# Bias of q, k and v: added by VectorE, or by a TensorE product of two bias lanes with a matrix of ones

## The chip, the core and the metric

The kernel runs on one core of a Trainium2 chip. The core has TensorE (matrix products into PSUM, eight banks), VectorE, ScalarE, GpSimd and SyncE, which here only issues DMAs. The metric is the device time of one execution in microseconds: the kernel as it was took 702.33 us in the median of three runs (701.91 to 702.37). In the rows of the profile the engines are called PE, PEld (TensorE's loads of weights), DVE (VectorE), ACT (ScalarE), POOL (GpSimd) and SP (SyncE); a q behind the name is the engine's issue of DMAs.

## The reference

The program is two pre-norm blocks over x of 2048 rows (tokens) by 256 columns, in float32. Each block is a mixer and a feed-forward part, each behind a layer norm and with its result added to x. The change lies in the first mixer:

```python
q = (x @ Wq + bq).reshape(B, L, GROUPS, HPG, HEAD_DIM)        # 4 groups, 8 heads each, 8 wide
kv = (x @ Wkv + bkv).reshape(B, L, GROUPS, 2, HEAD_DIM)
k, v = (kv[:, :, :, 0], kv[:, :, :, 1])
scores = jnp.einsum('blghd,blgd->blgh', q, k)[..., None] / math.sqrt(HEAD_DIM)
attn = jax.nn.softmax(scores, axis=-1)
out = attn * v[:, :, :, None, :]
```

Here x is the normalised x, Wq is 256x256 and Wkv 256x64. The softmax runs over a last axis of one element. After it come a mixture of eight experts (two for each row, and a shared one), a Mamba-like scan, and a gated feed-forward part with a Hadamard transform of its hidden rows.

## The kernel before

The program is written by hand, engine by engine: each engine's function lists its instructions in the order in which it issues them, and semaphores are the only links between them. Nothing reorders work; what stands first in an engine's list goes first.

Rows are in 16 tiles of 128, four tiles to a chunk of 512 rows (`TPC`, `NC` = 4 chunks). X stays on the chip. Products run in float32r, each as three of them (`mm3`, L395 to L399): the operands are split into a rounded high part and a rest, and high by high, high by low and low by high are summed in a PSUM bank.

The attention goes by chunks c = 0 to 3:

- SyncE loads X in four pieces, the constants K (an identity among them), Wq and Wkv, then the biases, each row of 256 and 64 copied to all 128 partitions of `bias_qkv` (L1042 to L1049), and then the weights of later stages.
- VectorE computes mean and variance of a chunk (`moments_of_x`, L1354 to L1364), ScalarE its root, VectorE the normalised rows xhat (`norm_scale`, L1377). TensorE turns xhat over by products with the identity (L1687), ScalarE copies the result rounded to xTh (L1186), VectorE subtracts for xTl (`dve_rest`, L1399).
- ScalarE rounds the staged weights (`split_high`, L382), GpSimd subtracts for the rest (`split_low`, L389).
- TensorE computes q, k and v of a tile into one bank of 128 x 320: two halves of the depth by three products, six products a tile, 24 a chunk (`qkv`, L1696). Banks 4 to 7 take turns, so a tile waits for the copy of the tile four before. ScalarE copies the bank to `qc` and `kvc` (L1200, L1201).
- VectorE adds the bias to `kvc` and `qc` of the whole chunk (L1414, L1415), multiplies q by k into `prod` (L1418), sums over each head (L1420), takes the maximum and subtracts it (L1422, L1424); ScalarE takes the exponential (L1193, behind the load of its table the first time), VectorE sums, inverts and multiplies (`attend`, L1430 to L1435). GpSimd multiplies by v (L1113) and adds to X (L1116).

The order on VectorE from chunk 0's scores on is: scores(0), xTl of chunk 2, scores(1), xTl of chunk 3, attend(0), scores(2), attend(1), scores(3), moments of the new X of chunk 0, attend(2), moments of chunk 1, normalised rows of chunk 0, and so on. On TensorE it is: turn over 0 and 1, q k v of 0, turn over 2, q k v of 1, turn over 3, q k v of 2 and of 3, and then, after a long pause, the turning over of the second norm. ScalarE copies q, k and v of chunk 2 ahead of the first exponential. GpSimd's list is: rest of Wq and Wkv, of the router's weights, attended(0) (L1113, L1116), rest of the shared expert's weights (L389, 128x1408), attended(1), attended(2), rest of more weights, attended(3).

Of the kernel before, what the change touches and what calls it, by code (L numbers as in the profile page):

```python
# [5 lines left out]
ALU = mybir.AluOpType  # L6
# [7 lines left out]
P = 128  # L14
# [31 lines left out]
def build_program(nc, x, consts, wq, bq, wkv, bkv, gate_t, w_gu_t, w_down_t, sw_gu_t, sw_down_t, w_in, conv_w,  # L46
# [4 lines left out]
    with ExitStack() as ctx:  # L51
        def sem(name):
            return ctx.enter_context(nc.semaphore(name))

        def sb(name, shape, dt=F32, where=ctx):
            return where.enter_context(nc.sbuf_tensor(name, shape, dt))
# [68 lines left out]
        def attention_region(r):  # L125
            return (sb("wqh", [P, KT, DM + KV], F32R, r), sb("wql", [P, KT, DM + KV], F32R, r),
                    sb("bias_qkv", [P, DM + KV], F32, r), attention_rows(r, 0))

# [8 lines left out]
        def attention_rest(r):  # L137
            return attention_rows(r, 1)

# [19 lines left out]

        rows1 = region(attention_rest, 2 * E * DM * 4)  # L160
        qc, kvc, att = zip(rows0, rows1)
# [97 lines left out]
        s_qkv, s_qkvb, s_prod, s_score = sem("qkv_in_psum"), sem("qkv_copied"), sem("qk_products"), sem("scores")  # L259
        s_biased = sem("qkv_biased")  # L260
        s_shift, s_exp, s_att, s_value, s_x1 = (sem("scores_shifted"), sem("scores_exp"), sem("attention_step"), sem("weighted_value"),
# [779 lines left out]
        def _(sp):  # L1041
            sp.dma_start(X[:, 0:TPC, :], x_t[:, 0:TPC, :]).then_inc(s_xld[0], 16)  # L1042
            sp.dma_start(K[:], consts.rearrange("p (i n) -> p i n", i=5)).then_inc(s_const, 16)
            stage_weights(sp, 0)
            for c in range(1, NC):
                sp.dma_start(X[:, c * TPC:(c + 1) * TPC, :], x_t[:, c * TPC:(c + 1) * TPC, :]).then_inc(s_xld[c], 16)
            sp.dma_start(bias_qkv[:, 0:DM], bc(bq.rearrange("(o n) -> o n", o=1), [P, DM])).then_inc(s_bias, 16)
            sp.dma_start(bias_qkv[:, DM:], bc(bkv.rearrange("(o n) -> o n", o=1), [P, KV])).then_inc(s_bias, 16)
            stage_weights(sp, 1)  # L1049
# [139 lines left out]
        def _(act):  # L1189
# [12 lines left out]

            norm_sqrt(act, 0)
            norm_sqrt(act, 1)
            norm_high(act, 0)
# [197 lines left out]
        def _(dve):  # L1403
# [3 lines left out]
            def scores(c):  # L1407

                (score, top, shift, _, _, _), (key, _) = attention_of(c)
                dve.wait_ge(s_qkvb, TPC * (c + 1))  # L1410
                if c == 0:
                    dve.wait_ge(s_bias, 32)
                q_rows, kv_rows = qc[c % 2][:], kvc[c][:]
                v.tensor_tensor(kv_rows, kv_rows, bc(bias_qkv[:, DM:].rearrange("p (o n) -> p o n", o=1), [P, TPC, KV]), ALU.add)  # L1414
                v.tensor_tensor(q_rows, q_rows, bc(bias_qkv[:, 0:DM].rearrange("p (o n) -> p o n", o=1), [P, TPC, DM]),  # L1415
                                ALU.add).then_inc(s_biased, 1)
                dve.wait_ge(s_biased, c + 1)
                v.tensor_tensor(heads_of(prod[c][:]), heads_of(qc[c % 2][:]), key, ALU.mult).then_inc(s_prod, 1)  # L1418
# [26 lines left out]

            moments_of_x(0)
            moments_of_x(1)
            norm_scale(dve, 0)
# [243 lines left out]
        def _(pe):  # L1692
# [3 lines left out]
            def qkv(c):  # L1696
                wait_split(pe, 0)
                pe.wait_ge(s_xTl, KT * (c + 1))
                for i in range(TPC):
                    t, cols = c * TPC + i, slice(i * P, (i + 1) * P)  # L1700
                    need(pe, s_qkvb, t - 3)
                    rows = qkv_bank(t)[:, 0:DM + KV]
                    for k in range(KT):
                        last = mm3(rows, xTh[:, c, k, cols], xTl[:, c, k, cols], wqh[:, k, :], wql[:, k, :], k == 0, k == KT - 1)
                    last.then_inc(s_qkv, 1)
# [208 lines left out]
```

## Time and profile before

| | us |
|---|---|
| median of three runs | 702.33 |
| the profiled execution | 699.69 |
| its span, first to last instruction | 697.7 |
| TensorE busy | 563.2 |
| VectorE busy | 473.0 |
| ScalarE busy | 291.4 |
| GpSimd busy | 232.1 |
| the attention, from the first statistics to those of the new X of chunk 1 | 4.12 to 59.31 |

The span is that of one execution taken by the hardware profiler. Busy times count only the instructions themselves; starts are in microseconds from the span's start. A bracket at the end of a row is the idle time of the engine just before the instruction, and what ended it. VectorE's rows can overlap by about a tenth of a microsecond at their ends.

### The profile page before, as it was taken

How to read it: one execution, taken by the hardware profiler on the slowest of the kernel's cores; microseconds unless marked ns; L12 is line 12 of the kernel's file. 1: busy time of each engine (PE TensorE's matmuls, PEld its weight loads, DVE VectorE, ACT ScalarE, POOL GpSimd, SP SyncE). 2: the span in 40 equal slices, each digit the busy share in tenths (PEclk: the TensorE clock that was granted, in tenths of full speed). 3: DMA queues.
4: the chain of work that ended last, by engine and by line, in shares of the span. 5: the costliest groups of instructions: out<-in, count | busy, mean ns of one | idle time of the engine just before them, and what ended most of it. 6: DMA issues, size and time to landing. Idle time of an engine off the chain costs nothing. (4 is left out here: it accounts for less than half of the span.)

```text
span 697.7 us, 9749 instructions
## 1 busy us (share of the span) xinstructions
PE 563.2 (81%) x3095; PEld 450.4 (65%) x3096; DVE 473.0 (68%) x934; ACT 291.4 (42%) x634; POOL 232.1 (33%) x182
## 2 busy tenths in 40 slices
PE   2721766999999987888976799999961798999997
PEld 1720345788887866666764366777640576989897
DVE  6999988544443555987866699999969744534341
ACT  2542341444544434577666244444441243323220
POOL 1075104433330540531000888888639100000000
PEclk9965787999999999899999899999985699999999
DMA  8200600333332310211001000000110000000001
GB/s 317 78 1 30 175 1 30 107 92 104 99 96 96 131 54 8 61 31 31 1 0 45 16 0 2 0 0 0 60 60 0 1 0 1 1 31 0 31 1 61
DMA packets 22640, 32.39 MB, mean 46 GB/s; under 512 B 3856, under 2 KB 18672, under 8 KB 22608
## 3 DMA queue, kind: packets, MB, share of 16 engines
q1 hardware_dynamic: 13584, 17.55, 7.5%
q0 software_dynamic: 3408, 9.31, 4.8%
q10 hardware_dynamic: 5616, 5.11, 2.1%
q8 instruction: 19, 0.31, 0.2%
q14 instruction: 13, 0.11, 0.1%
HBM read 22.66 MB, written 9.31 MB: 46 GB/s over the span
## 5 line engine op out<-in xcount | busy, mean ns | idle before, releaser
L1133 POOL DMA_INDIRECT gx<-normed_rows,row_i x39 | 39.4, 1010 | 95.3 <-PE bank L1799 52.4
L1687 PE MATMUL bank<-K,xhat 128*128 128x128 f32 x128 | 25.1, 334 | 54.9 <-DVE xhat L1377 54.9
L397 PE MATMUL bank<-xTh,w1h 128*128 128x512 f32 x128 | 53.5, 418 | 15.6 <-DVE xTl L1399 15.6
L1141 POOL DMA_INDIRECT xs<-slots_out,slot_i x32 | 36.9, 1152 | 74.1 <-DVE X L729 43.2
L994 DVE TENSOR_TENSOR h_act<-h_act,bank 128x512 f32<-128x512 f32 x32 | 22.0, 688 | 54.3 <-ACT h_act L954 54.3
L1687 PEld LDWEIGHTS bank<-K,xhat 128*128 128x128 f32 x128 | 18.2, 164 | 61.7 <-issue 52.9
L703 POOL TENSOR_TENSOR R<-K,dts 128x1024 f32<-128x1024 f32 x16 | 31.2, 1947 | 67.5 <-DVE dts L819 67.5
L954 ACT ACTIVATE h_act<-bank 128x512 f32<-128x512 f32 x32 | 19.1, 598 | 78.8 <-PE bank L399 78.8
L398 PE MATMUL bank<-xTl,w1h 128*128 128x512 f32 x128 | 51.8, 404 | 0.0
L399 PE MATMUL bank<-xTh,w1l 128*128 128x512 f32 x128 | 51.5, 402 | 0.0
L752 DVE SCALAR_TENSOR_TENSOR cv<-xin,cw,cv 128x512 f32<-128x512 f32 x48 | 35.6, 744 | 15.0 <-ACT cv L577 14.9
L397 PEld LDWEIGHTS bank<-xTh,w1h 128*128 128x128 f32 x128 | 25.1, 196 | 22.2 <-issue 12.9
L523 PEld LDWEIGHTS bank<-xdt,Mt 128*128 128x128 f32 x256 | 30.8, 192 | 10.4 <-issue 8.2
L399 PE MATMUL bank<-w2h,hl 128*128 128x256 f32 x128 | 36.3, 283 | 0.0
L398 PE MATMUL bank<-w2l,hh 128*128 128x256 f32 x128 | 36.3, 283 | 0.0
L397 PE MATMUL bank<-w2h,hh 128*128 128x256 f32 x128 | 36.3, 283 | 0.0
L1634 DVE TENSOR_TENSOR gxl<-bank,gxh 128x256 fp32r<-128x256 f32 x39 | 16.5, 424 | 28.9 <-ACT gxh L1289 28.9
L515 PE MATMUL bank<-R,K 128*128 128x512 f32 x64 | 32.0, 625 | 0.8 <-POOL R L703 0.8
L523 PE MATMUL bank<-xdt,Mt 128*128 128x64 f32 x256 | 30.6, 273 | 2.5 <-DVE ya L872 2.5
L397 PE MATMUL bank<-guh,gxh 128*128 x78 | 28.7, 368 | 4.7 <-issue 3.2
L1377 DVE TENSOR_SCALAR xhat<-X,mv,rstd 128x256 f32<-128x256 f32 x64 | 31.0, 531 | 0.5
L844 DVE TENSOR_TENSOR Mt<-Em,CBm 128x1024 f32<-128x1024 f32 x16 | 26.3, 1643 | 6.9 <-ACT Em L674 5.2
(281 smaller groups left out, 1840.3 us busy)
## 6 DMA issues: line engine op xcount, KB each, us to landing
slots_out<-yo ACTq DMA_DIRECT2D x39, 128.0 KB, 1.7
gul<-in_w_gu_t SPq DMA_DIRECT2D x4, 704.0 KB, 9.3
X<-in_x SPq DMA_DIRECT2D x4, 512.0 KB, 5.8
normed_rows<-xhat SPq DMA_DIRECT2D x4, 512.0 KB, 3.6
stage<-in_w_t SPq DMA_DIRECT2D x4, 512.0 KB, 3.4
out<-X SPq DMA_DIRECT2D x4, 512.0 KB, 2.9
stage<-in_w_in SPq DMA_DIRECT2D x2, 644.0 KB, 5.4
d1l<-in_w_down_t SPq DMA_DIRECT2D x2, 512.0 KB, 6.0
```

The lines of the kernel that those rows point to most:

```text
L397: nc.tensor.matmul(o, ah, bh, start=first, stop=False)
L398: nc.tensor.matmul(o, ah, bl, start=False, stop=False)
L399: return nc.tensor.matmul(o, al, bh, start=False, stop=last)
L515: last = nc.tensor.matmul(banks[1 + i][:], after, R[b][:, half_, :].rearrange("p h l -> p (h l)"), start=True, stop=True)
L523: last = nc.tensor.matmul(banks[3][:, h * HP:(h + 1) * HP], Mt[b][:, h, :], xdt[b][:, h, :], start=True, stop=True)
L703: g.tensor_tensor(R[b][:], bc(tri.rearrange("p (o l) -> p o l", o=1), full), bc(dts[:, 2, one, :].rearrange("p o h -> p h o"), full), ALU. ...
L752: v.scalar_tensor_tensor(cv[n % 3][:], xin[n % 3][:, k:k + CH], cw[:, m, k:k + 1], cv[n % 3][:], ALU.mult, ALU.add).then_inc(s_conv, 1)
L844: nc.vector.tensor_tensor(Mt[b][:], Em[:], bc(CBm[b][:].rearrange("p (o l) -> p o l", o=1), [P, NH, P]), ALU.mult).then_inc(s_Mt, 1)
L1133: g.indirect_dma_start(gx[j % 4][:], None, xn_dram, bass.IndirectOffsetOnAxis(row_i[:, j:j + 1], 0)).then_inc(s_gx[j % 4], 16)
L1141: g.indirect_dma_start(got[t % 4][:, k, :], None, ys_dram, bass.IndirectOffsetOnAxis(slot_i[:, k, t:t + 1], 0)).then_inc(s_got[t % 4], 16)
L1377: nc.vector.tensor_scalar(xhat[:, t, :], X[:, t, :], mv[:, t, 0:1], rstd[:, t:t + 1], ALU.subtract, ALU.mult).then_inc(s_xhat, 1)
L1687: last = nc.tensor.transpose(norm_bank(n, k)[:, i * P:(i + 1) * P], xhat[:, c * TPC + i, k * P:(k + 1) * P], ident)
```

## The change

The two biases are no longer added by VectorE. For each tile, a product of 128 x 320 is issued ahead of the six: its left operand is a matrix of ones (`ones_r`, 128x128), its right one `bias_r[:, 1]`, 128 rows deep, with the rounded bias in row 0, the rest of the bias in row 1 and zeros in the others. It begins the bank's sum (start=True), and the six products add to it. So ScalarE's copies already hold the bias, and VectorE's two additions and their semaphore go.

The operand is prepared once: ScalarE rounds the bias of all partitions (L1205 of the new file); VectorE makes a column `sign` with 1 in row 0, -1 in row 1 and 0 elsewhere from two columns of the identity, the bias of row 1 alone, a float32r copy of the ones, and from these the operand, high * sign + bias of row 1. These four stand between the moments of chunks 0 and 1, ScalarE's rounding between its first two roots, and the loads of the biases come ahead of those of X for chunks 1 to 3. TensorE waits for the operand ahead of each chunk's q, k and v.

```diff
@@ -124,7 +124,7 @@
 
         def attention_region(r):
             return (sb("wqh", [P, KT, DM + KV], F32R, r), sb("wql", [P, KT, DM + KV], F32R, r),
-                    sb("bias_qkv", [P, DM + KV], F32, r), attention_rows(r, 0))
+                    sb("bias_qkv", [P, 2, DM + KV], F32, r), attention_rows(r, 0))
 
         def attention_rows(r, i):
 
@@ -135,7 +135,7 @@
             return [sb(f"prod{c}", [P, TPC, DM], F32, r) for c in range(NC)]
 
         def attention_rest(r):
-            return attention_rows(r, 1)
+            return attention_rows(r, 1), sb("bias_r", [P, 2, DM + KV], F32R, r), sb("ones_r", [P, P], F32R, r), sb("sign", [P, 1], F32, r)
 
         def shared_region(r):
             return ([sb(f"s_act{i}", [P, CH], F32, r) for i in range(3)],
@@ -157,7 +157,7 @@
         d1h = sb("d1h", [P, E, DM], F32R, moe)
         d1l = sb("d1l", [P, E, DM], F32R, moe)
 
-        rows1 = region(attention_rest, 2 * E * DM * 4)
+        rows1, bias_r, ones_r, sign = region(attention_rest, 2 * E * DM * 4)
         qc, kvc, att = zip(rows0, rows1)
         kvc = kvc[0] + kvc[1]
         d2h = sb("d2h", [P, E, DM], F32R, moe)
@@ -257,7 +257,7 @@
         s_rstd, s_xhat, s_xT = sem("rstd"), sem("xhat_ready"), sem("xT_in_psum")
         s_xTh, s_xTl = sem("xT_high"), sem("xT_low")
         s_qkv, s_qkvb, s_prod, s_score = sem("qkv_in_psum"), sem("qkv_copied"), sem("qk_products"), sem("scores")
-        s_biased = sem("qkv_biased")
+        s_bhigh, s_bsplit = sem("bias_high"), sem("bias_split")
         s_shift, s_exp, s_att, s_value, s_x1 = (sem("scores_shifted"), sem("scores_exp"), sem("attention_step"), sem("weighted_value"),
                                                    sem("x_after_attention"))
         s_lT, s_lcopy, s_logit, s_lshift, s_lexp, s_route = sem("logits_by_expert"), sem("logits_copied"), sem("logits"), sem("logits_shifted"), sem("logits_exp"), sem("route_step")
@@ -1042,10 +1042,10 @@
             sp.dma_start(X[:, 0:TPC, :], x_t[:, 0:TPC, :]).then_inc(s_xld[0], 16)
             sp.dma_start(K[:], consts.rearrange("p (i n) -> p i n", i=5)).then_inc(s_const, 16)
             stage_weights(sp, 0)
+            sp.dma_start(bias_qkv[:, 0, 0:DM], bc(bq.rearrange("(o n) -> o n", o=1), [P, DM])).then_inc(s_bias, 16)
+            sp.dma_start(bias_qkv[:, 0, DM:], bc(bkv.rearrange("(o n) -> o n", o=1), [P, KV])).then_inc(s_bias, 16)
             for c in range(1, NC):
                 sp.dma_start(X[:, c * TPC:(c + 1) * TPC, :], x_t[:, c * TPC:(c + 1) * TPC, :]).then_inc(s_xld[c], 16)
-            sp.dma_start(bias_qkv[:, 0:DM], bc(bq.rearrange("(o n) -> o n", o=1), [P, DM])).then_inc(s_bias, 16)
-            sp.dma_start(bias_qkv[:, DM:], bc(bkv.rearrange("(o n) -> o n", o=1), [P, KV])).then_inc(s_bias, 16)
             stage_weights(sp, 1)
             for i in range(4):
                 place(sp, i)
@@ -1201,6 +1201,8 @@
                     a(kvc[c][:, i, :], qkv_bank(t)[:, DM:DM + KV], ACT.Copy).then_inc(s_qkvb, 1)
 
             norm_sqrt(act, 0)
+            act.wait_ge(s_bias, 32)
+            a(bias_r[:, 0, :], bias_qkv[:, 0, :], ACT.Copy).then_inc(s_bhigh, 1)
             norm_sqrt(act, 1)
             norm_high(act, 0)
             split_high(act, 0)
@@ -1408,13 +1410,6 @@
 
                 (score, top, shift, _, _, _), (key, _) = attention_of(c)
                 dve.wait_ge(s_qkvb, TPC * (c + 1))
-                if c == 0:
-                    dve.wait_ge(s_bias, 32)
-                q_rows, kv_rows = qc[c % 2][:], kvc[c][:]
-                v.tensor_tensor(kv_rows, kv_rows, bc(bias_qkv[:, DM:].rearrange("p (o n) -> p o n", o=1), [P, TPC, KV]), ALU.add)
-                v.tensor_tensor(q_rows, q_rows, bc(bias_qkv[:, 0:DM].rearrange("p (o n) -> p o n", o=1), [P, TPC, DM]),
-                                ALU.add).then_inc(s_biased, 1)
-                dve.wait_ge(s_biased, c + 1)
                 v.tensor_tensor(heads_of(prod[c][:]), heads_of(qc[c % 2][:]), key, ALU.mult).then_inc(s_prod, 1)
                 dve.wait_ge(s_prod, c + 1)
                 v.tensor_reduce(score, prod[c][:].rearrange("p t (n d) -> p (t n) d", d=HD), AX_X, ALU.add).then_inc(s_score, 1)
@@ -1444,6 +1439,14 @@
 
 
             moments_of_x(0)
+            dve.wait_ge(s_const, 16)
+            dve.wait_ge(s_set, 1)
+            dve.wait_ge(s_bhigh, 1)
+            v.tensor_tensor(sign[:], ident[:, 0:1], ident[:, 1:2], ALU.subtract).then_inc(s_bsplit, 1)
+            v.tensor_scalar(bias_qkv[:, 1, :], bias_qkv[:, 0, :], ident[:, 1:2], None, ALU.mult).then_inc(s_bsplit, 1)
+            v.tensor_copy(ones_r[:], ones[:])
+            dve.wait_ge(s_bsplit, 2)
+            v.scalar_tensor_tensor(bias_r[:, 1, :], bias_r[:, 0, :].bitcast(F32), sign[:], bias_qkv[:, 1, :], ALU.mult, ALU.add).then_inc(s_bsplit, 1)
             moments_of_x(1)
             norm_scale(dve, 0)
             moments_of_x(2)
@@ -1695,13 +1698,15 @@
 
             def qkv(c):
                 wait_split(pe, 0)
+                pe.wait_ge(s_bsplit, 3)
                 pe.wait_ge(s_xTl, KT * (c + 1))
                 for i in range(TPC):
                     t, cols = c * TPC + i, slice(i * P, (i + 1) * P)
                     need(pe, s_qkvb, t - 3)
                     rows = qkv_bank(t)[:, 0:DM + KV]
+                    mm(rows, ones_r[:], bias_r[:, 1, :], start=True, stop=False)
                     for k in range(KT):
-                        last = mm3(rows, xTh[:, c, k, cols], xTl[:, c, k, cols], wqh[:, k, :], wql[:, k, :], k == 0, k == KT - 1)
+                        last = mm3(rows, xTh[:, c, k, cols], xTl[:, c, k, cols], wqh[:, k, :], wql[:, k, :], False, k == KT - 1)
                     last.then_inc(s_qkv, 1)
 
             def router(c):
```

In the front of the program, SyncE's list of loads, as one piece of the difference:

```order
 L362 DMA stage<-in_wq 128x2x256
 L362 DMA stage<-in_wkv 128x2x64
-L1046 DMA X<-in_x 128x4x256 x3
-L1047 DMA bias_qkv<-in_bq 128x256
-L1048 DMA bias_qkv<-in_bkv 128x64
+L1045 DMA bias_qkv<-in_bq 128x256
+L1046 DMA bias_qkv<-in_bkv 128x64
+L1048 DMA X<-in_x 128x4x256 x3
 L362 DMA stage<-in_gate_t 128x2x8
 L326 DMA gul<-in_w_gu_t 128x1408 x4
```

The two bias loads have moved ahead of the three of X.

VectorE, in the front, after the change (names: `stats`, `mv`, `var` are the norm's statistics, `rstd` and `xhat` its scale and rows):

```order
L1356 BN_STATS stats<-X 128x6 x4
L1361 BN_AGGR mv<-stats 128x2 x4
L1366 TENSOR_SCALAR var<-mv 128x4
L1445 TENSOR_TENSOR sign<-K 128x1
L1446 TENSOR_SCALAR bias_qkv<-bias_qkv,K 128x320
L1447 CAST ones_r<-ones 128x128
L1449 SCALAR_TENSOR_TENSOR bias_r<-bias_r,sign,bias_qkv 128x320
L1356 BN_STATS stats<-X 128x6 x4
```

Four instructions stand between the statistics of chunk 0 and of chunk 1; before, the second BN_STATS followed the first TENSOR_SCALAR at once.

VectorE, from the attention step of chunk 0 to the scores of chunk 2, before (`att` holds scores and weights, `prod` the products of q and k):

```order
L1430 TENSOR_REDUCE att<-att 128x128
L1432 RECIPROCAL att<-att 128x128
L1435 TENSOR_TENSOR att<-att 128x128
L1414 TENSOR_TENSOR kvc<-kvc,bias_qkv 128x256
L1415 TENSOR_TENSOR qc<-qc,bias_qkv 128x1024
L1418 TENSOR_TENSOR prod<-qc,kvc 128x1024
L1420 TENSOR_REDUCE att<-prod 128x128
L1422 TENSOR_REDUCE att<-att 128x128
L1424 TENSOR_TENSOR att<-att 128x128
```

and after:

```order
L1425 TENSOR_REDUCE att<-att 128x128
L1427 RECIPROCAL att<-att 128x128
L1430 TENSOR_TENSOR att<-att 128x128
L1413 TENSOR_TENSOR prod<-qc,kvc 128x1024
L1415 TENSOR_REDUCE att<-prod 128x128
L1417 TENSOR_REDUCE att<-att 128x128
L1419 TENSOR_TENSOR att<-att 128x128
```

The product of q and k now follows the weights of chunk 0 directly; the same pair of rows is gone in the other three chunks.

TensorE, the first two tiles of q, k and v of chunk 0, after the change:

```order
L1690 MATMUL bank<-K,xhat 128x128 x16
L1707 MATMUL bank<-bias_r,ones_r 128x320
L397 MATMUL bank<-wqh,xTh 128x320
L398 MATMUL bank<-wql,xTh 128x320
L399 MATMUL bank<-wqh,xTl 128x320
L397 MATMUL bank<-wqh,xTh 128x320
L398 MATMUL bank<-wql,xTh 128x320
L399 MATMUL bank<-wqh,xTl 128x320
L1707 MATMUL bank<-bias_r,ones_r 128x320
L397 MATMUL bank<-wqh,xTh 128x320
```

One product of the bias operand and the ones stands ahead of each tile's six; before, a tile's six followed those of the tile before.

## Rows read from the trace of the kernel before

**Rows 1.** Busy time by stretch: PE, PEld, DVE, ACT, POOL, granted clock, DMA, GB/s.

```profile
8.00:59.30 51.30, 23.59 (x128) 21.24 (x128) 49.94 (x97) 24.67 (x60) 16.64 (x8) 0.81 0.26 96
19.00:36.00 17.00, 13.09 (x92) 12.64 (x90) 16.44 (x29) 10.93 (x33) 0.22 (x1) 1.00 0.15 51
36.10:39.60 3.50, 3.50 (x16) 3.50 (x15) 3.46 (x4) 1.39 (x7) 2.97 (x2) 0.52 0.01 2
```

**Rows 2.** Instructions in time: start, length, engine, line, names, [idle before].

```profile
8.11 1.41 DVE L1354 BATCH_NORM_STATS2 stats<-X 128x6 f32<-128x256 f32 x4 [2.10 <-DMA X<-in_x]
```

**Rows 3.** VectorE and GpSimd in time, chunks 0 to 2, same columns.

```profile
34.87 0.29 DVE L1430 TENSOR_REDUCE att<-att 128x128 f32<-128x128 f32 x1 [0.22 <-ACT att L1193]
...
36.39 0.42 DVE L1414 TENSOR_TENSOR kvc<-kvc,bias_qkv 128x256 f32<-128x256 f32 x1
...
36.55 2.07 POOL L1113 TENSOR_TENSOR prod<-att,kvc 128x1024 f32<-128x1024 f32 x1 [8.30 <-DVE att L1435]
...
36.72 2.98 DVE L1415 TENSOR_TENSOR qc<-qc,bias_qkv 128x1024 f32<-128x1024 f32 x1
...
38.70 3.22 POOL L1116 TENSOR_TENSOR X<-X,prod 128x1024 f32<-128x1024 f32 x1
...
39.74 3.27 DVE L1418 TENSOR_TENSOR prod<-qc,kvc 128x1024 f32<-128x1024 f32 x1
...
41.88 4.14 POOL L389 TENSOR_TENSOR sgul<-stage,sguh 128x1408 fp32r<-128x1408 f32 x1
...
44.61 1.56 DVE L1424 TENSOR_TENSOR att<-att 128x128 f32<-128x128 f32 x1
...
59.31 1.40 DVE L1354 BATCH_NORM_STATS2 stats<-X 128x6 f32<-128x256 f32 x4
```

**Rows 4.** VectorE in time, the first three instructions of the scores of chunk 0.

```profile
22.91 0.42 DVE L1414 TENSOR_TENSOR kvc<-kvc,bias_qkv 128x256 f32<-128x256 f32 x1
23.25 1.22 DVE L1415 TENSOR_TENSOR qc<-qc,bias_qkv 128x1024 f32<-128x1024 f32 x1
24.50 1.22 DVE L1418 TENSOR_TENSOR prod<-qc,kvc 128x1024 f32<-128x1024 f32 x1
```

**Rows 5.** SyncE in time, the issues of the two bias loads.

```profile
4.39 1.31 SPq L1047 DMA_DIRECT2D bias_qkv<-in_bq  x1
...
5.74 0.44 SPq L1048 DMA_DIRECT2D bias_qkv<-in_bkv  x1
```

**Rows 6.** DMA issues: out<-in, engine, count, KB each, us from issue to landing.

```profile
bias_qkv<-in_bq SPq DMA_DIRECT2D x1, 128.0 KB, 7.2
...
bias_qkv<-in_bkv SPq DMA_DIRECT2D x1, 32.0 KB, 6.5
```

**Rows 7.** Loads of X1 to X3 by line: ns min/median/max, first and last start.

```profile
L1046 SPq DMA_DIRECT2D X<-in_x x3: 469/507/537, 2.7 to 3.8; - x3
...
DMA to landing us min/median/max: 5.3/6.3/7.2
```

**Rows 8.** ScalarE in time: two copies from PSUM, the exponential's table.

```profile
22.15 0.22 ACT L1201 ACTIVATE kvc<-bank 128x64 f32<-128x64 f32 x1
...
26.26 0.38 ACT L1200 ACTIVATE qc<-bank 128x256 f32<-128x256 f32 x1 [0.38 <-PE bank L399]
...
33.23 1.28 ACT L1193 ACT_TABLE_LOAD   x1
```

**Rows 9.** TensorE in time, products of q, k, v in chunks 0, 2, 3.

```profile
17.56 0.47 PE L398 MATMUL bank<-wql,xTh 128*128 128x320 f32 x1
...
17.83 0.47 PE L399 MATMUL bank<-wqh,xTl 128*128 128x320 f32 x1
...
28.93 0.38 PE L397 MATMUL bank<-wqh,xTh 128*128 128x320 f32 x1 [1.83 <-POOL gtl L389]
...
32.37 0.31 PE L399 MATMUL bank<-wqh,xTl 128*128 128x320 f32 x1
...
34.75 0.39 PE L397 MATMUL bank<-wqh,xTh 128*128 128x320 f32 x1 [2.07 <-issue]
```

## The prediction

> **What bounds the kernel now.** I read the busy time by stretch first, then the front in order of time, then the four attention chunks engine by engine. From 8 to 59 us VectorE hardly stops, it is busy 49.94 of 51.30 us [rows 1], and its only long wait is 2.10 us for the second quarter of X just before [rows 2]. TensorE is busy for less than half of it. So until about 59 us the end of a chunk is set by VectorE, and by what VectorE itself waits for. Nothing later in the kernel is tied to absolute time: the routing and the experts start when VectorE has normalised the rows after attention, so a microsecond gained by 59 us should arrive at the end.
>
> The second thing to see is in [rows 3]. The addition to q takes 1.22 us in chunk 0 [rows 4] and 2.98 us in chunk 2. Look at the ends, not the lengths: GpSimd's product began at 36.55 and ended at 38.62, VectorE's q addition ended at 39.70, one plain addition later. GpSimd's addition to X began at 38.70, but ended at 41.92, some 2.2 us after VectorE's instruction was through. The product of q and k, issued at 39.74, ended at 43.01, again one plain 1.1 us after that. GpSimd's next (41.88 for 4.14) ended 3.0 us after 43.01, and VectorE's small subtraction of 44.61 took 1.56 us to end right behind it. So here instructions of the two engines with two SBUF inputs run one at a time, taking turns; reductions of one input (1.22 us at any time) do not take part. What the removed additions cost is therefore not their busy time but the turns that they take.
>
> **Part 1: the front, a loss.** Two bias transfers now go ahead of three of X. From the landings, X1, X2 and X3 arrive at about 8.05, 9.55 and 10.97: 1.46 us apiece. Behind them bq landed at 4.39 + 7.2 = 11.59 and bkv at 5.74 + 6.5 = 12.24 [rows 5 to 7], so the two cost 0.62 + 0.65 = 1.27 us of the queue. By bytes at X's rate (512 KB in 1.46 us) 160 KB would cost 0.45 us. Put ahead of X1, the bias lands at 8.05 - 1.46 + (0.45 to 1.27) = 7.05 to 7.85, and X1 at 8.5 to 9.3. The Trainium skill ("DMA: Bandwidth & Descriptors", Rules for kernel authors) says that transfers under 64 KB pay mostly overhead. By that rule 32 KB of bkv cost as in the row, 0.65 us, and not the 0.09 us of its bytes: the loss below would be the larger one, 1.65, and the trace agrees with it for bkv.
>
> Behind the bias stand ScalarE's rounding (128x320: between 0.38 for 256 columns and that plus 0.22 for another 64 [rows 8], say 0.44, and some 0.1 for each of two hand-overs) and four VectorE instructions: 128x1, 128x320 twice (a 128x256 addition takes 0.42 [rows 4], so under 0.5), and a 128x128 copy, which I put between 0.2 and 0.3; overlapped at their ends, some 1.2 us. Queued behind ScalarE's wait are the second square root and the first rounding of xT, behind VectorE's the statistics of X1, and TensorE and GpSimd wait for those. So the statistics of X1 start 0.65 + 1.2 us after the bias, at 8.9 to 9.7, later than X1 itself, in place of 8.11. I call this loss **s**: 0.8 to 1.6 us, taken as 1.3, nearer to the rows of the bias transfers than to bytes. All engines hang on this chain, so everything up to chunk 0 moves by s. TensorE's wait for the split bias costs nothing: the bias is ready some 7 us before the first products, which stand just ahead of 17.56 [rows 9]. X2 and X3 also come about 1 us later, but are used at 11.4 + s and 16.9 + s, after they are there.
>
> **Part 2: chunks 0 and 1, a gain that TensorE mostly takes.** VectorE is spared 24.50 - 22.91 = 1.59 us a chunk, or 3.2 us for two. TensorE gets four products a chunk of the same 128x320 shape as the others. At the high clock these follow each other every 0.147 us (27 steps from the start at 28.93 would be 3.97; before, 23 steps take 3.44, to 32.37), in the first seven of the kernel only every 0.267 (17.56 to 17.83) [rows 9]. So 0.59 us a chunk, up to 1.07. Their weights load beside other products as the rest do. In the before kernel TensorE has 1.83 us idle ahead of chunk 2, waiting for VectorE's xTl [rows 9]. Follow it now, in times of before plus s: chunk 0 is done 0.59 later, and ScalarE's copies end at 22.96, not 22.37 [rows 8], just when VectorE arrives. Chunk 1 is done 1.18 later, and its copies end at 26.76 + 1.18 = 27.9; VectorE arrives at 23.0 + 3.05 for the scores + 1.2 for xTl = 27.25 and waits 0.7. TensorE goes straight on to chunk 2 at about 28.0 (28.93 - 1.83 + 1.18, less some 0.25 by which neighbours overlap) and ends 0.04 + 3.97 + 0.31 later, at 32.35, where it ended at 32.68 before. ScalarE must copy this, load the table for the exponential (1.28) and compute it before VectorE can go on [rows 8]: its attention step for chunk 0 starts at 34.54 in place of 34.87 [rows 3]. So of 3.2 us **only 0.33** are left there, and VectorE idles some 2.3 us.
>
> **Part 3: chunks 2 and 3, the real gain.** I count from that attention step, 34.87 of before. Its weights end 1.52 later in both. What I replay is the rule of turns above with the lengths read there (GpSimd's product 1.85, its addition to X 2.24, its weight split 3.0; VectorE's product 1.2, a reduction 1.25).
>
> Before, the same replay: q's addition waits for GpSimd's product and ends at 4.83; q by k waits for the addition to X, 8.14; the small subtraction waits for the weight split, 11.2; chunk 1's weights 12.7; q's addition again waits, 16.0, and q by k, 19.35; then the rest of chunk 3, the statistics of chunk 0 and chunk 2's attention step, 24.4. The row says 59.31 - 34.87 = 24.44.
>
> After: q by k stands where the kv addition stood, 0.16 us ahead of GpSimd's product, and runs at once, to 2.74. GpSimd's product then runs to 4.55, and the subtraction ends just behind it, 4.62. Chunk 1's reduction and reciprocal run beside GpSimd's addition to X (to 7.0); its weights wait for that, 7.07. GpSimd's weight split takes the next turn, to 10.15; q by k of chunk 3 ends at 11.25. GpSimd's product of chunk 1 ends at 13.1 and the subtraction 13.17. The statistics run to 15.6 behind GpSimd's addition, chunk 2's attention step to 17.12. ScalarE's copies of chunk 3 end at 38.0, before they are needed. So 24.44 - 17.12 = 7.3 us. Should GpSimd's product win the first turn it is 0.15 less; should q by k of chunk 3 go ahead of the weight split, 1.4 more. From there on both engines stand to each other as before, so the lead is kept.
>
> **Sum.** 0.33 + 7.3 - 1.3 = 6.3 us. The profiled execution took 699.69 us (697.7 and 1.99 around it): 693.4. The median of the runs is 2.64 higher: **696.0 us**. Bounds: 1.4 more from the turn, 0.5 from s and 0.6 from an earlier rise of TensorE's clock (7 of its first products took the low clock's step) give 693.5.
>
> **Rivals.**
>
> *The waits only move.* The time for GpSimd's instructions is still paid, by whatever VectorE issues next. Then chunks 2 and 3 save only two plain additions, 3.2 us, and 0.33 + 3.2 - 1.3 = 2.2: 700.1. For it: the split of 3.0 us still stands in VectorE's way. Against: in the replay four turns are gone, and GpSimd works behind reductions that do not meet it.
>
> *The bias is late.* If bq and bkv land 7.2 us after their issue at about 2.75 and 3.2, as before, and not by their place in the queue, it is 10.4, s is about 4.1, and the gain 3.5: 698.8. Against it: X1, issued in that place, took 5.3.
>
> *TensorE stays at its low clock (slower).* Chunks 0 to 2 are now one chain on TensorE up to the exponential. Each product that takes 0.267 in place of 0.147 costs 0.12, and the gain is gone at 6.3 / 0.12 = 53 of the 77 that follow the first seven. All of them would cost 9.2: 705.2. 
>
> *Nothing arrives.* The change does what it says, but a later stage eats the lead, for instance by other stretches at the low clock: no row shows such a place, since transfers and engines there are released by the attention's own results.
>
> **How the numbers follow.** Forecast 0.66, waits that move 0.12, late bias 0.08, nothing arrives 0.08, low clock 0.06. A measurement of this kernel tells about 0.2% (1.4 us) from no change. The first three are faster: 0.86; same 0.08; slower 0.06. The range of 693.5 to 700.2 reaches from the lower bound of the forecast to the rival whose waits move; outside lie the last two and a little.
>
> **What would show it.** The statistics of X1 start between 8.9 and 9.7. TensorE shows no idle time between chunks 1 and 2. VectorE waits for ScalarE's exponential at chunk 0's attention step for about 2 us. The product of q and k takes 1.2 us in chunk 2 and about 4 in chunk 3. From the attention step of chunk 0 to the end of that of chunk 2 it is 17 us, not 24. I would be wrong if TensorE's products in chunks 0 to 2 show 0.267, if q by k waits 3 us in both late chunks, or if the bias lands after 9 us.

## The result and the profile after

The changed kernel took 695.53 us (691.84 to 696.01) beside 702.35 for the kernel before: a ratio of 0.989 (0.986 to 0.993). The profiled execution took 695.19 us, 4.5 less than that of before.

Executions of one and the same kernel spread by several microseconds (698.55 to 704.53 in eleven of the kernel before), and part of that arises after the attention, as the leads at the end of this section show. Two of the six executions of two_rows, the last experiment below, lie over 1.5% above its fastest, and its median is that of the other four. Terms of 1 us are therefore read at places inside the trace. I use four: the start of the statistics of X1; the **attention step** of chunk 0 (VectorE's first reduction of it); the length of the **turns** from there to the statistics of the new X of chunk 1; and the start of those statistics, the **mark** (59.31 before [rows 3]). The first fence shows the front of the changed kernel in order of time, ScalarE and VectorE together, with [idle before].

```profile
8.20 0.47 ACT L1205 ACTIVATE bias_r<-bias_qkv 128x320 fp32r<-128x320 f32 x1 [1.81 <-DMA bias_qkv<-in_bkv]
...
8.80 0.16 DVE L1445 TENSOR_TENSOR sign<-K 128x1 f32<-128x1 f32 x1 [2.66 <-ACT bias_r L1205]
...
9.31 0.55 DVE L1449 SCALAR_TENSOR_TENSOR bias_r<-bias_r,sign,bias_qkv 128x320 fp32r<-128x320 f32 x1
9.77 1.40 DVE L1356 BATCH_NORM_STATS2 stats<-X 128x6 f32<-128x256 f32 x4
```

The statistics of X1 start 1.66 us later than in [rows 2]. The DMA issues of the changed kernel (KB, us to landing), and then the loads of X1 to X3 by line:

```profile
bias_qkv<-in_bq SPq DMA_DIRECT2D x1, 128.0 KB, 4.2
...
bias_qkv<-in_bkv SPq DMA_DIRECT2D x1, 32.0 KB, 4.9
```

```profile
L1048 SPq DMA_DIRECT2D X<-in_x x3: 434/507/508, 3.7 to 4.8; - x3
...
DMA to landing us min/median/max: 5.7/6.9/7.9
```

bkv, issued at 3.26, landed at 8.16; X1, issued at 3.7, at 9.4, where [rows 7] gave 8.05. Both are late, and the statistics wait for the later of two chains that end 0.3 us apart. TensorE in time, from the first product of q, k and v to the first of chunk 3:

```profile
18.82 0.60 PE L1707 MATMUL bank<-bias_r,ones_r 128*128 128x320 f32 x1
19.23 0.47 PE L397 MATMUL bank<-wqh,xTh 128*128 128x320 f32 x1
19.49 0.47 PE L398 MATMUL bank<-wql,xTh 128*128 128x320 f32 x1
...
21.62 0.40 PE L399 MATMUL bank<-wqh,xTl 128*128 128x320 f32 x1
21.86 0.31 PE L397 MATMUL bank<-wqh,xTh 128*128 128x320 f32 x1
22.01 0.31 PE L398 MATMUL bank<-wql,xTh 128*128 128x320 f32 x1
...
29.32 1.03 PE L1690 MATMUL bank<-K,xhat 128*128 128x128 f32 x8
30.11 0.40 PE L1707 MATMUL bank<-bias_r,ones_r 128*128 128x320 f32 x1
...
34.15 0.31 PE L399 MATMUL bank<-wqh,xTl 128*128 128x320 f32 x1
34.63 0.39 PE L1707 MATMUL bank<-bias_r,ones_r 128*128 128x320 f32 x1 [0.17 <-issue]
```

The pause of 1.83 us ahead of chunk 2 [rows 9] is gone. The first 10 products are busy for over 0.43 us and, from the second on, follow each other every 0.267; the eleventh (21.62) is on the way to 0.147; the kernel before had 7 slow ones. VectorE and GpSimd from the first scores to the mark, answering to [rows 3, 4]:

```profile
25.07 1.23 DVE L1413 TENSOR_TENSOR prod<-qc,kvc 128x1024 f32<-128x1024 f32 x1 [0.40 <-ACT kvc L1201]
...
30.05 1.23 DVE L1413 TENSOR_TENSOR prod<-qc,kvc 128x1024 f32<-128x1024 f32 x1 [0.65 <-ACT kvc L1201]
...
36.66 0.29 DVE L1425 TENSOR_REDUCE att<-att 128x128 f32<-128x128 f32 x1 [2.28 <-ACT att L1193]
...
38.17 1.22 DVE L1413 TENSOR_TENSOR prod<-qc,kvc 128x1024 f32<-128x1024 f32 x1
38.34 2.87 POOL L1113 TENSOR_TENSOR prod<-att,kvc 128x1024 f32<-128x1024 f32 x1 [6.83 <-DVE att L1430]
...
41.28 2.35 POOL L1116 TENSOR_TENSOR X<-X,prod 128x1024 f32<-128x1024 f32 x1
...
42.57 1.21 DVE L1430 TENSOR_TENSOR att<-att 128x128 f32<-128x128 f32 x1
...
43.59 3.21 POOL L389 TENSOR_TENSOR sgul<-stage,sguh 128x1408 fp32r<-128x1408 f32 x1
43.71 4.18 DVE L1413 TENSOR_TENSOR prod<-qc,kvc 128x1024 f32<-128x1024 f32 x1
...
51.47 0.67 DVE L1366 TENSOR_SCALAR var<-mv 128x4 f32<-128x4 f32 x1
...
53.56 1.40 DVE L1356 BATCH_NORM_STATS2 stats<-X 128x6 f32<-128x256 f32 x4
```

The product of q and k takes 1.22 us in chunk 2 and 4.18 in chunk 3, where it sits out GpSimd's split of weights. From the attention step to the mark it is 16.90 us, before 24.44. The mark comes 5.75 us earlier.

The busy time by stretch (columns as [rows 1]) shows that VectorE is no longer the engine without gaps, 46.19 of 51.30 us, and that TensorE is busy for 16.83 of the 17.00 us from 19 to 36, where it was busy for 13.09. In the last line, the stretch in which TensorE was granted 0.52 of its full clock in the kernel before [rows 1], it is granted 1.00:

```profile
8.00:59.30 51.30, 25.05 (x145) 22.65 (x145) 46.19 (x105) 24.99 (x62) 21.11 (x11) 0.83 0.28 100
...
19.00:36.00 17.00, 16.83 (x109) 16.59 (x110) 14.01 (x33) 9.82 (x32) 0.22 (x1) 1.00 0.20 64
...
36.10:39.60 3.50, 2.88 (x20) 2.62 (x18) 2.84 (x5) 3.49 (x12) 1.26 (x1) 1.00 0.01 2
```

At the first gather of expert rows the lead is still 113.39 - 107.54 = 5.85 us, but the spans of the two profiled executions differ by 4.6. On the way the lead moves in both directions: it is 5.40 at the last of these gathers (206.06, 200.66), 7.14 at the last gather of the experts' results (317.02, 309.88), and 4.71 at GpSimd's first instruction of the scan (385.51, 380.80). The stretch between the last two, in the changed kernel and then in the one before, holds the same instructions:

```profile
309.88:380.80 70.92, 56.22 (x273) 43.50 (x271) 46.83 (x119) 47.58 (x85) 0.94 (x1) 0.90 0.06 19
```

```profile
317.02:385.51 68.49, 53.14 (x273) 41.09 (x271) 46.83 (x119) 47.45 (x85) 0.95 (x2) 0.97 0.06 20
```

The same 273 products are busy for 56.22 us at a granted clock of 0.90 and for 53.14 at 0.97, and the stretch takes 2.43 us longer. This execution spent more of it at the lower of TensorE's two levels, 1.2 GHz. From 200.66 to 230.59 it was the other way round: 0.95 before (206.06 to 237.57) and 1.00 here, 1.58 us gained. So 4.6 is seen at the end where 5.85 had arrived.

### The profile page after: what moved, and what is told of

It is laid out like the page before. It is cut to its first block and busy times, and to the rows that moved or that the text cites. A ratio compares the mean times of both kernels' runs of the same rounds, so it can differ in the third digit from the quotient of the medians.

```text
span 693.1 us, 9781 instructions
## 1 busy us (share of the span) xinstructions
PE 566.5 (82%) x3111; PEld 453.6 (65%) x3112; DVE 463.9 (67%) x930; ACT 291.7 (42%) x635; POOL 229.9 (33%) x182
## 5 line engine op out<-in xcount | busy, mean ns | idle before, releaser
L523 PEld LDWEIGHTS bank<-xdt,Mt 128*128 128x128 f32 x256 | 30.7, 192 | 10.4 <-issue 8.2
```

The lines of the kernel that those rows point to most:

```text
L523: last = nc.tensor.matmul(banks[3][:, h * HP:(h + 1) * HP], Mt[b][:, h, :], xdt[b][:, h, :], start=True, stop=True)
```

## The experiments

All at the four places, with the number of TensorE's first products of q, k and v that were busy for over 0.43 us ("slow"), and the times. "Before" is the median of the kernel before, run beside it.

| kernel | X1 statistics | attention step 0 | turns | mark | slow | median, before | ratio |
|---|---|---|---|---|---|---|---|
| before | 8.11 | 34.87 | 24.44 | 59.31 | 7 | | |
| changed | 9.77 | 36.66 | 16.90 | 53.56 | 10 | 695.53, 702.35 | 0.986-0.993 |
| loads_ahead | 10.04 | 36.79 | 24.43 | 61.22 | 8 | 703.57, 701.87 | 1.001-1.004 |
| front_only | 10.22 | 36.97 | 24.43 | 61.40 | 9 | 703.52, 701.87 | 0.999-1.004 |
| no_bias | 8.32 | 33.74 | 16.90 | 50.64 | 12 | 691.40, 701.87 | 0.984-0.988 |
| products_free | 7.88 | 35.03 | 16.91 | 51.94 | 12 | 694.22, 701.87 | 0.987-0.990 |
| late_prep | 8.23 | 35.99 | 16.92 | 52.91 | 17 | 694.40, 701.70 | 0.987-0.992 |
| exp_early | 9.70 | 34.82 | 16.93 | 51.75 | 15 | 693.02, 701.70 | 0.987-0.992 |
| split_later | 9.87 | 36.76 | 15.68 | 52.44 | 10 | 694.71, 701.70 | 0.988-0.994 |
| all_three | 8.00 | 32.40 | 15.68 | 48.08 | 9 | 691.19, 701.70 | 0.984-0.989 |
| changed_again | 9.96 | 36.88 | 16.91 | 53.79 | 11 | 695.19, 701.94 | 0.988-0.995 |
| two_rows | 9.50 | 44.13 | 16.93 | 61.06 | 28 | 709.69, 701.94 | 1.011-1.019 |
| all_three_again | 9.60 | 33.93 | 15.69 | 49.62 | 9 | 691.06, 701.94 | 0.981-0.988 |

**What the front costs: loads_ahead and front_only.** The first is the kernel before with only the order of the loads changed:

```diff
+            sp.dma_start(bias_qkv[:, 0:DM], ...)      # and bias_qkv[:, DM:]
             for c in range(1, NC):
                 sp.dma_start(X[:, c * TPC:(c + 1) * TPC, :], ...)
-            sp.dma_start(bias_qkv[:, 0:DM], ...)      # and bias_qkv[:, DM:]
```

> The kernel before with one edit: the two bias loads go ahead of those of X1 to X3; additions and products stay as before. Theory (the front is a chain from X1's landing on, and the bias transfers take their place in the queue): in the changed kernel X1 landed at 3.73 + 5.7 = 9.43 instead of 8.05, so the statistics of X1 start at about 9.4 instead of 8.11, everything behind follows, 1.3 us slower: 703.7. Rival (the front has slack, a late X1 is made up before chunk 0's scores): 702.3.

The second is the changed kernel with the loads and the preparation, but without the products and with VectorE's additions put back:

```diff
-                    mm(rows, ones_r[:], bias_r[:, 1, :], start=True, stop=False)
...
+                v.tensor_tensor(kv_rows, kv_rows, ..., ALU.add)
+                v.tensor_tensor(q_rows, q_rows, ..., ALU.add).then_inc(s_biased, 1)
```

> The kernel before with the whole front of the change (loads ahead, rounding on ScalarE, the four VectorE instructions) but without the products and with the two additions still on VectorE. Theory (the bias chain and X1's landing run side by side, the later one counts): statistics of X1 at 9.8 as in the changed kernel, 1.66 later than before, 704.0 us, only 0.3 more than with the loads alone. Rival (the preparation adds up with the late X1): 1.3 + 1.2 = 2.5, 704.9.

The order of the loads alone delays X1's statistics by 1.93 us, the whole front by 2.11. In loads_ahead the statistics wait for X1 itself:

```profile
10.04 1.41 DVE L1354 BATCH_NORM_STATS2 stats<-X 128x6 f32<-128x256 f32 x4 [3.90 <-DMA X<-in_x]
```

The delay stands unchanged at the mark (1.91 and 2.09). So the front has no slack, and its two parts don't add up: rounding and preparation lie almost wholly beside the wait for X1. It is the 160 KB ahead of X1 that cost, and more than I had allowed for them. Each of these figures is from one trace, but over all kernels of the table the two orders stay apart: the statistics of X1 start at 9.50 to 10.22 in the seven with the new order of loads, and at 7.88 to 8.32 in five of the six with the old one; the sixth, all_three_again, is at 9.60.

**What the additions and the products are worth: no_bias and products_free.** no_bias is the kernel before without VectorE's two additions. products_free also issues a product per tile, of the same shape as the change's, on operands that are there anyway:

```diff
+                    mm(rows, xTh[:, c, 0, cols], wqh[:, 0, :], start=True, stop=False)
```

> The kernel before without the two additions of the bias; nothing takes their place, the bias is left out of the result. Theory (VectorE and GpSimd take turns, ScalarE's exponential of chunk 0 hangs on TensorE's chunk 2): the attention step of chunk 0 starts 1.6 earlier (33.2), from there to the statistics of the new X of chunk 1 it takes 16.9 instead of 24.4: 9.1 less, 693.2 us. Rival one (what counts is the additions' busy time, 1.68 + 8.39): 10.1 less, 692.3. Rival two (the waits only move to the next instruction): 1.6 + 3.2 = 4.8 less, 697.5.

> As no_bias, with TensorE's 16 extra products but no bias and nothing in the front: each tile begins with a product of the same shape from operands that lie there anyway (the first high by high product, which is thus counted twice; the bias is left out). Theory (up to the exponential of chunk 0 the 12 products of chunks 0 to 2 lie on the path, less the idle time that TensorE had ahead of chunk 2): attention step of chunk 0 at 34.5 to 35.0, 1.3 to 1.8 later than in no_bias, then again 16.9: 694.5 to 695.0. Rival one (products hide behind VectorE): as no_bias, 693.2. Rival two (the changed kernel's front costs nothing): as the changed kernel, 695.5.

VectorE in time in no_bias, at three of the places:

```profile
8.32 1.41 DVE L1354 BATCH_NORM_STATS2 stats<-X 128x6 f32<-128x256 f32 x4 [2.29 <-DMA X<-in_x]
...
33.74 0.29 DVE L1423 TENSOR_REDUCE att<-att 128x128 f32<-128x128 f32 x1 [1.70 <-ACT att L1193]
...
50.64 1.40 DVE L1354 BATCH_NORM_STATS2 stats<-X 128x6 f32<-128x256 f32 x4
```

The mark comes 8.67 us earlier than before, 9.1 was expected. The end time alone could not tell the replay of turns from the mere busy time of the additions, which gave 692.3 at the end; the mark can: the turns last 16.90 us, as in the changed kernel, without any bias product in the kernel. That the waits only move is refuted here. products_free differs from no_bias in TensorE's 16 extra products alone. Counted from the X1 statistics, its attention step comes at 27.15 us instead of 25.42: the products cost 1.73 us on the path, the expected 1.3 to 1.8, and nothing after it.

So the change adds up from its parts. Without additions 8.88 us are gained (8.67 and the 0.21 by which X1 was later); the products take 1.73, the front 1.66: 5.5, against 5.75 measured.

**Taking the losses away: late_prep, exp_early, split_later, all_three.** late_prep puts the loads of the bias behind X again, prepares later, and makes the bias product a tile's last:

```diff
             norm_sqrt(act, 2)
+            act.wait_ge(s_bias, 32)
+            a(bias_r[:, 0, :], bias_qkv[:, 0, :], ACT.Copy).then_inc(s_bhigh, 1)
...
             dve_rest(dve, 0)
+            dve.wait_ge(s_const, 16)      # and the four instructions of the preparation
...
+                    if t == 0:
+                        pe.wait_ge(s_bsplit, 3)
+                    mm(rows, ones_r[:], bias_r[:, 1, :], start=False, stop=True).then_inc(s_qkv, 1)
```

> The changed kernel with its bias prepared later: the bias loads back behind X, ScalarE's rounding behind its third square root, VectorE's four instructions behind xTl of chunk 0, and the bias product at the end of each tile's sum instead of ahead of it. Theory (the front's 1.7 us come from what stands ahead of X1's statistics, and VectorE has room while TensorE computes chunk 0): X1's statistics at 8.1, attention step of chunk 0 at 35.0 to 35.4 instead of 36.66, then 16.9 as before, statistics of the new X of chunk 1 at 51.9 to 52.3 instead of 53.56: 694.0 us. Rival (the four instructions cost VectorE their 1.2 us wherever they stand): attention step at 36.2, 695.1.

X1's statistics are back at 8.23, 1.54 us earlier than in the changed kernel, but the mark gained only 0.65. TensorE in time tells why:

```profile
21.42 0.47 PE L398 MATMUL bank<-wql,xTh 128*128 128x320 f32 x1
21.69 0.47 PE L399 MATMUL bank<-wqh,xTl 128*128 128x320 f32 x1
21.96 0.40 PE L397 MATMUL bank<-wqh,xTh 128*128 128x320 f32 x1
22.20 0.32 PE L398 MATMUL bank<-wql,xTh 128*128 128x320 f32 x1
```

It began q, k and v 1.5 us earlier, at 17.29, but the fast step set in at the same time as in the changed kernel. Of its products 17 and not 10 were slow, and each costs 0.12: 0.84 of the missing 0.89.

exp_early lets ScalarE compute the first exponential ahead of its copies of chunk 2, since these no longer have time to spare:

```diff
-            qkv_rows(2)
             exp(0)
+            qkv_rows(2)
```

> The changed kernel with one line moved: ScalarE loads its table and takes the exponential of chunk 0 ahead of its copies of q, k, v of chunk 2. Theory (VectorE's idle 2.28 us ahead of the attention step of chunk 0 is only this order: the exponential waits for TensorE's chunk 2): attention step at 34.4 instead of 36.66, then 16.9: 2.3 less, 693.2 us. Rival (the copies of chunk 2 then come late and hold up the product of q and k of chunk 2, so the wait only moves): attention step at 34.4, but from there 19 instead of 16.9, 695.5.

The wait of 2.28 us ahead of the attention step is gone, and the step comes at 34.82. A wait of 0.76 for the second exponential is new:

```profile
40.27 0.28 DVE L1425 TENSOR_REDUCE att<-att 128x128 f32<-128x128 f32 x1 [0.76 <-ACT att L1193]
```

The turns still last 16.93, since VectorE would otherwise have sat that time out behind GpSimd: the next multiplication of `att` takes 0.38 us here (at 41.58) and 1.21 in the changed kernel (at 42.57). The mark is 1.81 earlier than in the changed kernel, in spite of 15 slow products.

split_later moves GpSimd's split of weights behind the second chunk's step, out of the way of q by k of chunk 3:

```diff
             attended(0)
-            split_low(pool, g, 2)
             attended(1)
+            split_low(pool, g, 2)
```

> The changed kernel with one line moved: GpSimd splits the shared expert's weights (its turn of 3.0 us) behind the attention of chunk 1 instead of ahead of it. Theory (turns): the product of q and k of chunk 3 takes 1.2 instead of 4.18 us, the weights of chunk 2 wait for the split instead; from the attention step of chunk 0 to the statistics of the new X of chunk 1 it takes 15.7 instead of 16.9: 1.2 less, 694.3 us. Rival one (the split costs VectorE the same wherever it stands): 16.9, 695.5. Rival two (no turns, VectorE was slow for another reason): the product stays at 4 us.

VectorE and GpSimd in time:

```profile
43.81 1.21 DVE L1413 TENSOR_TENSOR prod<-qc,kvc 128x1024 f32<-128x1024 f32 x1
...
49.21 3.16 POOL L389 TENSOR_TENSOR sgul<-stage,sguh 128x1408 fp32r<-128x1408 f32 x1
...
50.49 2.03 DVE L1430 TENSOR_TENSOR att<-att 128x128 f32<-128x128 f32 x1
```

q by k of chunk 3 drops from 4.18 to 1.21 us, and the weights of chunk 2 wait for the split instead: 15.68, expected 15.7. At the first gather only 0.34 of the 1.12 us gained at the mark is left (107.20 against 107.54), and its 694.71 is not told apart from the changed kernel. The missing 0.78 goes at one place of the second norm, here in split_later and then in the changed kernel:

```profile
72.84 1.06 ACT L331 ACTIVATE d1h<-d1l 128x1024 fp32r<-128x1024 f32 x1 [2.00 <-DMA d1l<-in_w_down_t]
...
74.03 0.18 DVE L1371 RECIPROCAL rstd<-std 128x4 f32<-128x4 f32 x1 [1.82 <-ACT std L1181]
```

```profile
73.18 1.06 ACT L331 ACTIVATE d1h<-d1l 128x1024 fp32r<-128x1024 f32 x1 [0.85 <-DMA d1l<-in_w_down_t]
...
74.36 0.18 DVE L1371 RECIPROCAL rstd<-std 128x4 f32<-128x4 f32 x1 [1.04 <-ACT std L1181]
```

ScalarE rounds a piece of the experts' weights there, ahead of the square root that VectorE needs, and waits for the load of that piece. VectorE's wait behind it is between 0.86 and 2.62 us in the kernels of the table.

all_three is these three edits together, later run again beside the changed kernel.

> The changed kernel with the three edits together: bias prepared late, exponential of chunk 0 early, weight split behind the attention of chunk 1. Theory (each takes away another wait): attention step of chunk 0 at 32.7 to 33.1, then 15.7, statistics of the new X of chunk 1 at 48.6 instead of 53.56: 5.0 less than the changed kernel, 690.5 us. Rival (the three share a wait): the best of them alone, 693.2.

> The changed kernel itself once more, beside the others of this call. Theory: 5.75 us less than before at the statistics of the new X of chunk 1, so about 6 less at the end; the executions spread by some 2 us either way through TensorE's clock in later stages: 694 to 697.

> The three edits together once more, on the same chip as the changed kernel. Theory: 4.2 to 5.5 us less than the changed kernel beside it. Rival (the earlier 691.2 came from a chip or from executions with a better clock): less than 2 us less.

At the mark all_three is 5.48 us ahead of the changed kernel (5.0 expected): 1.77 at the statistics of X1, 2.49 from there to the attention step, 1.22 in the turns. That is more than the edits gave one by one (0.65 + 1.81 + 1.12 = 3.58), mainly because only 9 products were slow here, and 17 and 15 in late_prep and exp_early. In all_three_again X1 landed 1.6 us late without a change in the program, and the lead over changed_again is 4.17 at the mark (53.79 - 49.62). In the medians on the same chip it is 4.13, 691.06 beside 695.19, just short of the 4.2 to 5.5 expected; that is 1.5% under the kernel before. This version beats both kernels.

**Are the 126 rows of zeros a waste? two_rows.** The bias product with only the two rows that hold numbers:

```diff
-                    mm(rows, ones_r[:], bias_r[:, 1, :], start=True, stop=False)
+                    mm(rows, ones_r[0:2, :], bias_r[0:2, 1, :], start=True, stop=False)
```

> The changed kernel with the bias product only two rows deep: the ones and the bias operand are read on 2 of the 128 partitions, which hold all that is not zero; the preparation stays as it is. Theory (a product's place in the stream goes by its 320 columns, not by its depth): bias products follow each other's neighbours in the same 0.147 us as with 128 rows, the time is that of the changed kernel. Rival one (the 126 rows of zeros cost): 16 products shorter, 0.5 to 1 us less. Rival two (a change of shape in the stream costs a gap at each of the 16 places): 0.1 to 0.2 us each, 1.5 to 3 us more on the path.

It is slower than the kernel before. TensorE in time, one short product between full ones at the fast step, in chunk 1:

```profile
30.75 0.30 PE L398 MATMUL bank<-wql,xTh 128*128 128x320 f32 x1
30.89 0.31 PE L399 MATMUL bank<-wqh,xTl 128*128 128x320 f32 x1
31.13 0.41 PE L1707 MATMUL bank<-bias_r,ones_r 2*128 2x320 f32 x1
31.47 0.41 PE L397 MATMUL bank<-wqh,xTh 128*128 128x320 f32 x1
31.72 0.31 PE L398 MATMUL bank<-wql,xTh 128*128 128x320 f32 x1
```

The steps are 0.24 into it, 0.34 out of it and 0.25 after it, where 0.147 is usual, so a tile takes 31.13 to 32.54 = 1.41 us in place of 1.03. At the slow step it takes 2.46 (20.97 to 23.43) in place of 1.87, and all 28 products of chunk 0 stayed there, to 27.95. VectorE's wait for the exponential grows accordingly:

```profile
44.13 0.29 DVE L1425 TENSOR_REDUCE att<-att 128x128 f32<-128x128 f32 x1 [3.81 <-ACT att L1193]
```

Counted from the X1 statistics the attention step is 7.7 us later than in the changed kernel: 4 tiles by 0.59 and 8 by 0.38 are 5.4, 18 more slow products 2.2, and a slower turning over of chunk 2 (1.56 us, 1.04 in the changed kernel) 0.5, together 8.1, 0.4 more than measured. The turns are again 16.93. At the mark the kernel is 7.5 behind the changed one, but in the median 14.5; its profiled execution, 703.07, was its fastest, and where the others lost another 6 to 10 us stays open.

## Why the prediction was right, and where it missed

The forecast of 696.0 us met 695.53, and its mechanism, the turns, is shown. Three terms were mis-sized, two to the kernel's cost and one to its gain, and that the median was met to 0.5 us is luck in part.

- **Part 1, "s: 0.8 to 1.6 us, taken as 1.3": mis-sized.** It measured 1.66, and the loads alone 1.93. The step that failed is the price of the two transfers in the queue, "0.45 to 1.27": X1 landed 1.4 us later, in loads_ahead about 1.9. The bias itself landed at 8.16 and not by 7.85. The chain behind it took 1.6 us and not 1.85. The two errors nearly cancel, which is why the statistics of X1, at 9.77, are only just beyond the 8.9 to 9.7 given. That X2 and X3 stay uncritical held.
- **Part 2, "only 0.33 are left": wrong in sign, by size.** Counted from the X1 statistics the attention step came at 26.89 us after 26.76 before, a loss of 0.13. The waits of VectorE were those worked out (0.40, 0.65 and 2.28 for 0.05, 0.7 and 2.3) and TensorE went straight on. Missing are 0.46 us, nearly all of it in the slow start of TensorE's products. The slow start cost 0.98 us before (eight steps, 17.16 to 19.32, less 8 x 0.147) and 1.42 after (eleven, 18.82 to 21.86): 0.44. I had carried over the seven of one trace as a constant; across the kernels with full products it was 7 to 17.
- **Part 3, "24.44 - 17.12 = 7.3": held.** 24.44 - 16.90 = 7.54, the turns in the order of the replay: q by k of chunk 2 ahead of GpSimd's product (38.17, 38.34), the split of weights ahead of q by k of chunk 3 (43.59, 43.71). In one point the replay was too simple: VectorE's 128x4 instruction, which the replay let run freely, took 0.67 us at 51.47 in place of 0.17 and ended just behind GpSimd's addition to X (49.77 for 2.34). The Trainium skill ("SBUF — State Buffer", Who interferes with whom) says that an instruction of VectorE with two SBUF inputs contends with one of GpSimd that reads SBUF, and that the order of issue decides who is blocked. The trace agrees: the same q by k takes 1.22 us when it is issued 0.17 ahead of GpSimd and 4.18 when issued 0.12 behind, and split_later turns 4.18 into 1.21 by that order alone.
- **Sum.** 6.3 forecast, 5.75 at the mark: -0.36 from s, -0.46 from Part 2, +0.24 from Part 3. The medians lie 6.8 apart, the profiled executions 4.5. The added 2.64 from the profiled execution to the median covered that difference, but with executions that spread by as much that is luck and no evidence.
- **Rivals.** The waits that only move fell with no_bias and split_later. The late bias fell: it landed at its place in the queue, at 8.16 and not at 10.4. TensorE at the slow step was there in part, three or four more products of the 53 that would have used the gain up. Behind that the change spared TensorE slow products: 12 of chunk 3 took the step of 0.267 in the kernel before, after the pause of 2.07 us [rows 9]; with a pause of 0.17 its 28 products follow each other every 0.147 from the second on. VectorE was not waiting for these. two_rows shows a kernel that a slow TensorE in chunks 0 to 2 does make slower than before, some 5.4 us of it by the short products themselves. Nothing arrives: the lead was whole at 107 us, and the granted clock of later stretches differs between executions by more than a microsecond's worth either way.

## What to carry to other kernels

Where two engines take turns, an instruction taken off one of them is worth its turn and not its length, and which one goes first can be moved by a list's order: replay the turns, then look where the next engine in line (here TensorE and ScalarE's copies ahead of the exponential) takes the gain over. Small loads put ahead of one that everything waits for were paid in full here; load them behind, and consume their result last. Don't take the count of slow products at the start of a stream from one execution.

## What was not expected of the hardware

A product two rows deep, 1/64 of the operand, made TensorE slower than one of 128 rows: 0.38 us a tile at the fast step, 0.59 at the slow one, at its way in and its way out. The Trainium skill ("TensorEngine Tiling (Array Packing)", Key Properties) says that a change of the tiling mode drains TensorE. The trace agrees in that the extra lies at both ends of the short product; that the two rows are such a change (the row says 2\*128 for 128\*128) no run here shows by itself.

The slow step at the start of the products lasted for 7 to 17 of them in kernels with full products, while the granted clock read 1.00 from 19 us on in the changed kernel, over products at 0.267. In these traces the step of the products tells the slow start, and that column doesn't. Starting earlier gave back, in late_prep, 0.84 of the saved 1.54 us in such products; all_three began as early (17.06 and 17.29) and had 9 of them, so this is no rule.
